# One semaphore per eight gathers in the first pass of a graph network kernel

**Profile.** One profiled execution on the slowest core, in us unless ns is written; L12 is line 12 of the kernel. 1 busy time (PEld: TensorE's weight loads), 2 busy tenths in 40 slices (PEclk: granted clock), 3 DMA queues, 4 the chain that ended last, 5 costly groups with the idle time before them and its releaser, 6 DMA issues.

```text
span 8758.8 us, 45308 instructions
## 1 busy us (share of the span) xinstructions
PE 3033.1 (35%) x10118; PEld 1764.7 (20%) x10118; DVE 5806.6 (66%) x6415; ACT 2856.8 (33%) x2225; POOL 6379.4 (73%) x6734
## 2 busy tenths in 40 slices
PE   2555555554322222222242222222243222223224
PEld 1111111111221122122122122111222112222222
DVE  1766767676477776667656667777665777666775
ACT  1666666666122222222232222222232222222223
POOL 6777777776777777777667777777757777777774
PEclk9877777777655656666666565666666666666666
DMA  3555555554444444444344444444424444444442
GB/s 55 194 199 181 181 181 181 188 184 163 138 140 138 140 145 137 135 135 135 104 138 135 135 135 136 142 136 146 141 73 146 137 141 146 136 135 135 135 134 73
DMA packets 402651, 1245.04 MB, mean 142 GB/s; under 512 B 193381, under 2 KB 251190, under 8 KB 357670
## 3 DMA queue, kind: packets, MB, share of 16 engines
q0 software_dynamic: 215104, 429.19, 18.1%
q1 hardware_dynamic: 166758, 466.07, 15.2%
q10 hardware_dynamic: 20736, 349.23, 10.0%
HBM read 806.18 MB, written 437.84 MB: 142 GB/s over the span
## 4 chain that ended last, share of the span: by engine, by line
POOL 67%; issue 23%; DVE 3%; PE 3%; DMA 1%; ACT 1%; DVEq 1%; POOLq 0%; SPq 0%; ACTq 0%
POOL G L604 66%; POOL s2exp L623 1%; POOL S L610 1%; PE PS L898 0%; DVE S L1775 0%; PE PS L909 0%; PE PS L852 0%; DMA G<-xTd 0%; POOL G L649 0%; PE PS L881 0%; DVE SXt L1943 0%; PE PS L867 0%; DVE SXt L1950 0%; PE PS L819 0%; DMA hTd<-G 0%
## 5 line engine op out<-in xcount | busy, mean ns | idle before, releaser
L604 POOL DMA_INDIRECT G<-tabkv,srcI x4704 | 4438.5, 944 | 1444.0 <-issue 1444.0
L842 PE MATMUL PS<-Wkvp,EA 128*128 128x256 f32 x4704 | 1605.9, 513 | 4267.4 <-DVE PX L1994 4162.3
L842 PEld LDWEIGHTS PS<-Wkvp,EA 128*128 128x128 f32 x4704 | 1203.0, 264 | 4669.7 <-DVE PX L1994 4330.6
L604 POOL DMA_INDIRECT G<-tab,srcI x1568 | 1481.3, 945 | 508.3 <-issue 501.3
L1228 ACT ACTIVATE QQ<-QQ 128x3584 f32<-128x3584 f32 x84 | 538.8, 6414 | 3139.5 <-DVE PX L1994 3029.1
L1991 DVE TENSOR_TENSOR PS<-PS,G 128x512 f32<-128x512 f32 x588 | 408.8, 695 | 1516.5 <-DMA G<-tabkv,srcI 1516.5
L1247 ACT ACTIVATE S<-SXt 128x4480 f32<-128x4480 f32 x81 | 663.6, 8192 | 1236.8 <-DVEq L2005 1236.8
L1950 DVE TENSOR_TENSOR_SCAN SXt<-PS,SXt 128x456 f32<-128x456 f32 (+2 forms) x783 | 765.2, 1049 | 12.4
L1976 DVE TENSOR_TENSOR_SCAN QQ<-PS,QQ 128x456 f32<-128x456 f32 x672 | 679.4, 1082 | 111.5 <-ACT QQ L1228 97.3
L1994 DVE TENSOR_TENSOR PX<-PS,QQ 128x512 f32<-128x512 f32 x588 | 625.2, 1063 | 44.2 <-issue 0.4
L759 PE MATMUL PS<-hid,W2raw 128*64 128x512 f32 x1568 | 477.7, 709 | 331.6 <-ACT hid L1067 322.5
(11 more groups left out here) (360 smaller groups left out, 4043.5 us busy)
## 6 DMA issues: line engine op xcount, KB each, us to landing
st<-S ACTq DMA_DIRECT2D x81, 2240.0 KB, 7.8
EA<-eaT SPq DMA_DIRECT2D x84, 1792.0 KB, 7.8
QQ<-qexp SPq DMA_DIRECT2D x84, 1792.0 KB, 7.3
st<-S ACTq DMA_DIRECT2D x27, 3668.0 KB
G<-tabkv,srcI POOLq DMA_INDIRECT x4704, 2.5
xe<-in_edge_attr SPq DMA_DIRECT2D x28, 1792.0 KB, 7.3
qexp<-zeros SPq DMA_DIRECT2D x28, 1792.0 KB, 11.3
eaT<-eaC ACTq DMA_DIRECT2D x28, 1792.0 KB
```

The costliest lines, as they stand in the source:

```text
L604: nc.gpsimd.indirect_dma_start(out=G[:, u, t, :], out_offset=None, in_=tab[:, :], in_offset=IND(ap=srcI[:, u, t:t + 1], axis=0)).then_inc( ...
L842: last = mm(PS[:, b + j // 2, 2 * P * (j % 2):2 * P * (j % 2) + 2 * P], EA[:, u, 4 * s + j, :], Wkvp[:, :], start=True, stop=True)
```

**Old kernel.**

| what | value |
|---|---|
| time, median of 3 runs (lowest to highest) | 8766.93 us (8762.54 to 8770.08) |
| span of the profiled execution, first to last instruction | 8758.8 us |
| GpSimd busy | 6379.4 us, 73% |
| VectorE busy | 5806.6 us, 66% |
| TensorE busy (matmul) | 3033.1 us, 35% |
| ScalarE busy | 2856.8 us, 33% |
| chain that ended last | GpSimd 67%, issue 23%, VectorE 3% |

**Computes.**

```python
def _forward(v, pre_w, Wa, att_w, Wg, gate_w, src, dst):        # the first pass
    z = v @ Wa
    z_src, z_dst = z[src], z[dst]                               # gathers by source node
    e = jnp.concatenate([pre_w * z_src, z_dst], axis=1) @ att_w
    e = jax.nn.leaky_relu(e, NEG_SLOPE)[:, 0]
    ex = jnp.exp(e - segment_max(e, dst)[dst])
    alpha = ex / jnp.maximum(segment_sum(ex, dst)[dst], 1e-30)
    h = segment_sum(alpha[:, None] * z_src, dst)
    gate_proj = (pre_w * v[src]) @ Wg
    ...                                                         # max and mean by dst, sigmoid
    return g_val * h

x = _layernorm(x + _L0_gnn_ref(...))                            # first pass
x = _layernorm(x + _L1_gnn_ref(...))                            # three layers
```

**Patch.** The first pass's `got0` and `got0_end` go. Its gathers signal the fourteen semaphores of the layers, now called `got`, eight gathers each. VectorE waits for all seven of a chunk's groups (five, then two, in the last chunk) where it waited for one semaphore. The layers' thresholds count the first pass as one round more. No gather, no operation on data and no buffer is changed.

```diff
-        got0 = [sem(f"got0_{u}") for u in range(2)]
-        got1 = [[sem(f"got1_{u}_{k}") for k in range(PT)] for u in range(2)]
+        got = [[sem(f"got_{u}_{k}") for k in range(PT)] for u in range(2)]
-        got0_end = sem("got0_end")
...
-            def gathers(u, G, tab, got, steps=range(C)):
+            def gathers(u, G, tab, steps=range(C)):
                 for t in steps:
                     nc.gpsimd.indirect_dma_start(out=G[:, u, t, :], out_offset=None, in_=tab[:, :],
-                                                 in_offset=IND(ap=srcI[:, u, t:t + 1], axis=0)).then_inc(got(t), 16)
+                                                 in_offset=IND(ap=srcI[:, u, t:t + 1], axis=0)).then_inc(got[u][t // 8], 16)
...
                     hold(pool, waits_pool, done0, 2 * i + u + 1)
-                    gathers(u, G0, tab0, lambda t: got0[u])
+                    gathers(u, G0, tab0)
...
+            def landed(u, rounds, i, groups):
+
+                for k in groups:
+                    dve.wait_ge(got[u][k], rounds * (NCH // 2 * 128) + i * 128 + 128)
...
                 if not last:
                     masks(0, C)
-                    dve.wait_ge(got0[u], i * (16 * C) + 16 * C)
+                    landed(u, 0, i, range(PT))
                     dve.sem_inc(seen0, 1)
                     attended(c, u, 0, C, SY)
                 else:
                     masks(0, CT)
...
-                    dve.wait_ge(got0[u], i * (16 * C) + 16 * CT)
+                    landed(u, 0, i, range(CT // 8))
                     attended(c, u, 0, CT, SYA)
...
-                    dve.wait_ge(got0_end, 16 * (C - CT))
+                    landed(u, 0, i, range(CT // 8, PT))
...
                         steps = slice(8 * s, 8 * s + 8)
-                        dve.wait_ge(got1[u][s], l * (NCH // 2 * 128) + i * 128 + 128)
+                        landed(u, l + 1, i, [s])
```

More of the change, by code:

```diff
@@ L614, in _ @@
             pool.wait_ge(idx0[0], 16)
-            gathers(0, G0, tab0, lambda t: got0[0])
+            gathers(0, G0, tab0)
             pool.wait_ge(p_rp, 16)
@@ L627, in _ @@
             pool.wait_ge(idx0[1], 16)
-            gathers(1, G0, tab0, lambda t: got0[1])
+            gathers(1, G0, tab0)
             with pool.Fori(1, NCH // 2 - 1) as i:
@@ L632, in _ @@
                     hold(pool, waits_pool, done0, 2 * i + u + 1)
-                    gathers(u, G0, tab0, lambda t: got0[u])
+                    gathers(u, G0, tab0)
             pool.wait_ge(idx0[0], 16 * (NCH // 2))
             pool.wait_ge(done0, NCH - 1)
-            gathers(0, G0, tab0, lambda t: got0[0])
+            gathers(0, G0, tab0)
             pool.wait_ge(idx0[1], 16 * (NCH // 2))
             pool.wait_ge(done0, NCH)
-            gathers(1, G0, tab0, lambda t: got0[1] if t < CT else got0_end)
+            gathers(1, G0, tab0)
             def fix_and_fetch(st, R, o, outs, rows):
@@ L673, in _ @@
                         hold(pool, waits_pool, done1, l * NCH + c + 1)
-                        gathers(u, G1, tabkv, lambda t: got1[u][t // 8], range(C // 2))
+                        gathers(u, G1, tabkv, range(C // 2))
                         hold(pool, waits_pool, kv_ready, (l * NCH + c) * PT + 1)
-                        gathers(u, G1, tabkv, lambda t: got1[u][t // 8], range(C // 2, C))
+                        gathers(u, G1, tabkv, range(C // 2, C))
                 fix_and_fetch(st1, R1, l + 1, [(st1_out, (l + 1) * (16 * (NCH + 1)) + 16)], rows1)
```

**Outcome.** The edit hardly moved the run time (-0.3%).

The changed kernel takes 8738.37 us (median of 7 runs, 8733.51 to 8746.77) against 8766.93 us (median of 7, 8761.59 to 8770.08): a ratio of 0.997 with a 95% interval of 0.9961 to 0.9979. It is faster by 18 to 34 us, 28.6 us between the medians. The profiled execution spans 8740.5 us against 8758.8 us.

The account below looks back on a forecast made before the run. The prediction took GpSimd's gather issue to set the pace, unchanged at 0 us, with VectorE's extra waits hidden except about 0.2 us in the last chunk. Added to 8766.93 us, that gave 8767 us, between 8757 and 8778.

Parts of the forecast that it names:

- GpSimd sets the pace in the first pass: First pass: GpSimd's gather order sets the pace; VectorE waits for each chunk's last gather, 25 waits, 470.3 us in all.
- GpSimd issues gathers without a break, and its pitch stays the same, so 0 us there: First pass: gathers 1.25 us apart, about 70 us per chunk of 56; semaphore changes leave that pitch: 0 us.
- The six more waits of VectorE are hidden: First pass: six more VectorE waits per full chunk, 1.2 us, fall within its 18.9 us wait for the last gather.
- The 0.2 us that the forecast put on the last chunk: Last chunk of the first pass: VectorE reaches its second part late, so one extra wait is exposed, about 0.2 us.
- Nothing can start earlier: VectorE, first pass: no work is put between the new waits, so no operation starts earlier; no gain.
- The way to the other side: VectorE's extra waits exposed in first pass and layers: some 150 us, about 8918 us; slower by over 0.2% given 0.07.

**Why the prediction was wrong.**

The main cause of the measured gain is a stall of GpSimd that the prediction missed. With all 56 gathers of a chunk on one semaphore, GpSimd stood still for about 2.1 us instead of 0.30 us after the first gather of every odd chunk from chunk 3 on: thirteen times, 23.9 us in the first pass, on the engine that sets the pace there. With the gathers split over several semaphores it doesn't. The idle time ahead of the first pass's gathers fell from 501.3 to 477.5 us with eight gathers on each semaphore. With the old kernel's semaphores only doubled, 28 gathers on each, it fell to 477.5 us as well, and that kernel took 8742.17 us against 8765.12 us. That is the gain; 23.8 us lie inside the interval of 18 to 34 us. At the first gather of the layers the profiled executions of the two kernels stand 24.75 us apart. The rest up to the 28.6 us between the medians is no more than what the layers, which issue the same gathers in every kernel here, differ by from one profiled execution to another: 6426 to 6443 us in eight of them.

Point by point:

- *GpSimd sets the pace in the first pass.* Right: taking 23.8 us of its idle time away shortened the kernel by about as much.
- *GpSimd issues gathers without a break, and its pitch stays the same, so 0 us there.* This is the step that failed: the old way had thirteen breaks, worth 23.9 us, and the change took them away. The forecast read the pitch of 1.25 us from a few gathers in the middle of a chunk and multiplied by 56, and it asked only whether changing semaphores more often would slow GpSimd down. It never asked whether the old way had a cost of its own. (The two neighbouring gathers of a layer that it showed, at 4037.98 and 4039.23 us, signal one semaphore; the boundary lies ahead of the next, at 4040.48 us, and the pitch is 1.25 us there too, so that reading holds.) The page of the kernel before held the hint: issue time per gather was 501.3 / 1568 = 0.320 us in the first pass and 1444.0 / 4704 = 0.307 us in the layers, which issue the same kind of gather with eight on a semaphore. The difference of 0.013 us, times 1568, is some 20 us. The gaps also stood as pieces of 2.1 us in the chain that ended last, 142 us apart, that is every two chunks.
- *The six more waits of VectorE are hidden.* Right. With the old semaphores and six more waits added at that place, each on a semaphore that was already met, the kernel took 8765.19 us against 8765.12 us, ratio 0.9999 (0.999 to 1.0009). VectorE waits some 19 us for the last gather of chunk 12 in either kernel. The 0.2 us that the forecast put on the last chunk are too small to be read from these times; VectorE's wait for that chunk's first 40 gathers fell from 6.16 to 0.27 us.
- *Nothing can start earlier.* Wrong in its result: VectorE's order is unchanged, but it reaches the gathered rows earlier because the gathers land earlier, by 3.4 us in chunk 5 and by 21.7 us in chunk 26.
- *The way to the other side* (150 us of exposed waits) did not come about: the six waits cost nothing that can be seen. The forecast looked for its risk in the engine that waits, and the change acted on the engine that issues.

Why a chunk's worth of gathers on one semaphore makes GpSimd stand still is not settled. Several explanations fell. It isn't the numbers of the semaphores: with 128 and 129, with 127 and 128 swapped, and with 191 and 192 the gaps stayed where they were, 501.0 to 501.1 us of idle time each time. With 191 and 192 the semaphore that GpSimd awaits ahead of each chunk (`done0`) also had the number that it has in the changed kernel, 128. And a changed kernel whose numbers step from 127 to 128 between its buffers had none, 477.8 us. It isn't the number of VectorE's waits, by the kernel with six more. Nor is it VectorE standing at its wait or waking from it, or the reload of the indices that follows: at chunk 3 the gap ran from 378.69 to 380.81 us, while VectorE was still busy with other work and came to the gathered rows only at 385.3 us, and at chunk 27 there is no reload left, yet both have the gap. VectorE at chunk 3, in the kernel before:

```profile
375.29 3.89 DVE L1500 TENSOR_REDUCE mu<-xe 128x56 f32<-128x3584 f32 x1 [0.60 <-issue]
...
379.55 3.89 DVE L1504 TENSOR_TENSOR xe<-xe,PS 128x3584 f32<-128x3584 f32 x1
...
385.32 0.23 DVE L1566 TENSOR_TENSOR al<-G,ewC 128x56 f32<-128x56 f32 x1
```

It isn't GpSimd's program being loaded or jumping: each of these kernels runs 6734 GpSimd instructions that count as busy, the DMA queues that carry instructions move nothing from 400 to 2085 us, where twelve of the gaps lie, and chunk 27, which has a gap, stands behind the loop that issues chunks 2 to 25. Whether the length of the run counts, or the number of gathers on a semaphore, or that only two semaphores took turns, wasn't tried; nor where between 28 and 56 it begins, or why only the odd chunks have it.

The Trainium skill, page "DMA: Bandwidth & Descriptors", section "Why a DMA increments its semaphore by 16 and not by 1", says that a DMA issued by GpSimd always adds 16 increments, one per DMA engine, and that only the full 16 mean that its data is there. The trace agrees: in the kernel before, chunk 13's first gather, started at 1086.21 us, has 16 landings on its semaphore, from 1088.43 to 1088.77 us. So eight gathers make the 128 of the new thresholds. The Trainium skill, page "Perfetto Trace Analysis", section "DMA Instruction — SWDGE (GPSIMD)", says that the profile ends such an instruction when its descriptors are written, not when the data has moved. The trace agrees: that gather is busy for 0.94 us, and its last landing comes 2.56 us after its start. What GpSimd does in the thirteen gaps between such intervals no run here shows.

**What to carry to other kernels.**

Where an engine issues without a break and sets the pace, sum its idle time per instruction over a whole stage, and compare it with a stage that issues the same instruction another way; a pitch read from a few neighbours hides rare gaps. Where a long series of indirect gathers signals one semaphore, try several (here 28 or 8 gathers on each in place of 56): with one more wait for a chunk, or six, VectorE lost nothing that can be seen, as it stood waiting anyway. The cause of the stall is open, so measure it in each kernel. A change of signalling alone can be worth time, so its effect on the engine that issues is part of the sum, not only that on the engine that waits.

**What was not expected of the hardware.**

GpSimd stalled 2.08 to 2.21 us, with no wait that the profile shows, after the first gather of every second chunk from chunk 3 on, when two semaphores took 56 indirect gathers each in turn; with four semaphores of 28 gathers, or fourteen of eight, the gathers of those chunks all stood 0.30 to 0.31 us apart. Chunk 1, which comes after 51 other indirect DMAs on other semaphores, had no such gap.
